# Moving the second norm of four tiles into the attention's last tile, choosing experts on logits, and a full-height second down product in a mixture-of-experts decoder layer

**Profile.** One profiled execution on the slowest core, in us unless ns is written; L12 is line 12 of the kernel. 1 busy time (PEld: TensorE's weight loads), 2 busy tenths in 40 slices (PEclk: granted clock), 3 DMA queues, 4 the chain that ended last, 5 costly groups with the idle time before them and its releaser, 6 DMA issues.

```text
span 985.8 us, 18497 instructions
## 1 busy us (share of the span) xinstructions
PE 896.3 (91%) x5206; PEld 555.4 (56%) x5207; DVE 503.7 (51%) x1287; ACT 397.9 (40%) x786; POOL 250.7 (25%) x482
## 2 busy tenths in 40 slices
PE   4599999879999999997879992999999999999986
PEld 2376767554444444435556771666666666577764
DVE  6176666547878888855654341322222222236664
ACT  1133333246676767675332230233333333322221
POOL 2043434301111111112116576000000000057772
PEclk7799999889999999997899996999999999999998
DMA  4656666571332343200002222132322323233331
GB/s 118 155 142 165 151 168 147 140 150 46 88 87 61 70 87 87 47 3 0 2 7 85 74 104 99 33 96 85 96 89 92 95 86 96 74 92 96 107 107 43
DMA packets 94483, 88.01 MB, mean 89 GB/s; under 512 B 12700, under 2 KB 83052, under 8 KB 94444
## 3 DMA queue, kind: packets, MB, share of 16 engines
q1 hardware_dynamic: 60512, 48.00, 19.6%
q10 hardware_dynamic: 27596, 22.21, 8.0%
q0 software_dynamic: 6336, 17.31, 5.5%
HBM read 51.04 MB, written 36.04 MB: 88 GB/s over the span
## 4 chain that ended last, share of the span: by engine, by line
PE 73%; POOL 9%; DVE 7%; issue 5%; ACT 4%; ACTq 2%; DMA 0%; SPq 0%; POOLq 0%; DVEq 0%
PE bank L1042 10%; PE bank L1057 9%; PE bank L858 7%; PE bank L974 7%; PE bank L846 6%; PE bank L785 6%; POOL spare L637 5%; POOL back L648 3%; PE bank L1049 3%; PE bank L736 3%; PE bank L689 3%; PE bank L991 2%; PE bank L1036 2%; PE bank L743 2%; PE bank L725 2%
## 5 line engine op out<-in xcount | busy, mean ns | idle before, releaser
L1400 DVE TENSOR_REDUCE nmax<-bank 128x2 f32<-128x512 f32 x256 | 164.3, 686 | 50.1 <-PE bank L785 48.6
L974 PE MATMUL bank<-w13T,aT_all 128*128 128x352 f32 x448 | 158.2, 478 | 0.0
L1200 ACT ACTIVATE arena<-bank 128x1024 f32<-128x1024 f32 x128 | 126.8, 1015 | 12.8 <-PE bank L846 12.8
L648 POOL DMA_INDIRECT back<-y_rows,slot_i x66 | 67.1, 1017 | 252.6 <-DMA y_rows<-yg 233.8
L1042 PE MATMUL bank<-w13T,xgT 128*128 x324 | 110.0, 462 | 0.1
L1057 PE MATMUL bank<-w2T,hidT 128*128 (+1 forms) x324 | 99.0, 404 | 0.5 <-ACT hidT L1285 0.5
L974 PEld LDWEIGHTS bank<-w13T,aT_all 128*128 128x128 f32 x448 | 82.6, 197 | 28.5 <-issue 3.3
L1237 ACT ACTIVATE dsilu<-bank 128x176 f32<-128x176 f32 x112 | 35.6, 318 | 154.0 <-PE bank L974 153.8
L785 PE MATMUL bank<-ks,qs 128*128 128x256 bf16 x512 | 79.7, 276 | 1.4 <-DVE nmax L1400 0.9
L1057 PEld LDWEIGHTS bank<-w2T,hidT 128*128 128x128 f32 (+1 forms) x324 | 54.5, 187 | 44.6 <-issue 27.6
L858 PE MATMUL bank<-arena,vs 128*32 128x256 f32 x1024 | 77.9, 389 | 0.8 <-ACT arena L1200 0.7
(11 more groups left out here) (181 smaller groups left out, 1301.9 us busy)
## 6 DMA issues: line engine op xcount, KB each, us to landing
xg<-spare SPq DMA_DIRECT2D x81, 128.0 KB, 2.1
y_rows<-yg ACTq DMA_DIRECT2D x81, 128.0 KB, 1.8
spare<-w2T SPq DMA_DIRECT2D x64, 128.0 KB, 2.3
qs<-spare SPq DMA_DIRECT2D x32, 256.0 KB, 4.3
spare<-w2T SPq DMA_DIRECT2D x64, 96.0 KB, 3.8
ks<-spare SPq DMA_DIRECT2D x32, 192.0 KB, 3.4
aT_all<-in_L_ffn_w ACTq DMA_DIRECT2D x16, 352.0 KB
w2T<-in_ctx SPq DMA_DIRECT2D x32, 64.0 KB, 3.1
```

The source lines that it names most:

```text
L648: pool.indirect_dma_start(out=back[t % 3][:, k, :], out_offset=None, in_=y_rows[:, :], in_offset=bass.IndirectOffsetOnAxis(ap=slot_i[:, n: ...
L974: mm = pe.matmul(bUp[n % 3], aT_all[:, t, c, :], w13T[:, 2 * m + h, c, :], start=(c == 0), stop=(c == DC - 1))
L1200: act.activation(prob2[:, k, :, :, :].rearrange("p c h q -> p (c h q)"), sT[k % 2][:, :], ACT.Exp, scale=SCALE).then_inc(s_ex, 1)
L1400: dve.tensor_reduce(nmax2[b][:, :, h % 2, h // 2], sS[h % 2][:, :].rearrange("p (c f) -> p c f", c=DC), AX.X, ALU.max, negate=True).then_i ...
```

**Timings so far.**

| what | value |
|---|---|
| time, median of 3 runs | 987.89 us (987.19 to 989.39) |
| profiled execution, its own time | 987.51 us |
| span of the profiled execution | 985.8 us |
| mean granted clock of TensorE | 0.956 |
| TensorE (PE) busy | 896.3 us, 91% |
| VectorE (DVE) busy | 503.7 us, 51% |
| ScalarE (ACT) busy | 397.9 us, 40% |
| GpSimd (POOL) busy | 250.7 us, 25% |
| PE busy from 450 to 520 us | 56.57 of 70 us |
| PE busy from 520 to 590 us | 68.26 of 70 us |
| PE busy from 590 to 620 us | 11.94 of 30 us |
| PE busy from 640 to 900 us | 259.22 of 260 us |

**Task.**

```python
x = layernorm(x + self_attention(x, Wq, Wk, Wv, Wo))
x = layernorm(x + gamma * cross_attention(x, ctx, ctx))        # 8 heads
scores = softmax(x @ gate_w.T)                                 # 16 experts
topk_w, topk_ids = top_k(scores, 6)
topk_w = topk_w / (topk_w.sum(-1) + 1e-20)
combine = einsum('tk,tke->te', topk_w, one_hot(topk_ids, 16))
for w13_e, w2_e, c_e in experts:                               # inner width 176
    g, u = split(x @ w13_e.T)
    out += c_e * ((silu(g) * u) @ w2_e.T)
out += swiglu(x, sw13, sw2)                                    # shared expert, inner width 352
return layernorm(x + out)
```

**Modification.** The second norm of tiles 0 to 3 and the transposes of three of them are moved into the cross-attention's last tile. The result of the cross-attention is written in the order of the rows at once, so that the copy that ordered it (`order_back`) goes away. Experts are chosen by the largest logits, in smaller batches, and the exponentials and shares are worked out later for all tiles together. The dense tasks of the first 13 tiles are interleaved with the norm of tiles 4 to 12 in a new order, the slots are computed earlier in the sequence of tasks, and the late norms stand elsewhere between the scatters. The second down product of a sorted block uses all 128 rows; the rows of the hidden block beyond 176 are zero.

```diff
-BATCH = ((0, 4), (4, 8), (8, TS), (TS, TS + NF), (TS + NF, T))
 EARLY = TS + NF
-FIRST = (EARLY - 2) // 2
+HEAD = 4
+BATCH = ((0, 4), (4, 6), (6, 8), (8, 10), (10, TS), (TS, EARLY), (EARLY, T))
+ROWS = ((0, 4), (4, 8), (8, TS))
+FIRST = (EARLY - HEAD + 1) // 2
...
+        score = sb("score", [P, T, E + 8])
+        esum = sb("esum", [P, T])
...
+        def x2_bank(t):
+            return (b1, b2)[t // 2][:, t % 2 * D:(t % 2 + 1) * D] if t < HEAD else b0[:, 0:D]
...
-            for t in range(EARLY):
+            for t in range(HEAD):
+                rstd_norm2(t)
+            waits(pool, (s_on, B + 1))
+            for p in range(2):
+                pool.memset(dhid[p][:, I:R1], 0.0).then_inc(s_pad, 1)
+            for p in range(3):
+                pool.memset(hid[p][:, I:], 0.0).then_inc(s_pad, 1)
+            for t in range(HEAD, EARLY):
                 rstd_norm2(t)
             for t in range(TS):
                 scatter(t)
-                if EARLY + t < T:
-                    rstd_norm2(EARLY + t)
+                if t % 2 and EARLY + t // 2 < T:
+                    rstd_norm2(EARLY + t // 2)
...
+            def turn_back(t):
+                pe.wait_ge(s_on, NB * t + NB + 1)
+                if t == 0:
+                    pe.wait_ge(s_n2T, B)
+                else:
+                    pe.wait_ge(s_l3, 3 * (t - 1) + 1)
+                for c in range(DC):
+                    mm = pe.transpose(b7[:, c * P:(c + 1) * P], aT_all[:, t, c, :], ident[:, :])
+                mm.then_inc(s_bk, 1)
+
+            def prepare(t):
+                pe.wait_ge(s_x2, t + 1)
+                if t == 0:
+                    pe.wait_ge(s_mx, H * B + 2)
+                if t > HEAD:
+                    pe.wait_ge(s_x2T, t)
+                to = x2_bank(t)
+                for c in range(DC):
+                    mm = pe.transpose(to[:, c * P:(c + 1) * P], x1_all[:, t, c * P:(c + 1) * P], ident[:, :])
+                mm.then_inc(s_x2p, 1)
+
             def step2(t, p, left, i):
 
                 p1, p2 = (p + 1) % 3, (p + 2) % 3
+                ending = isinstance(t, int) and t == T - 1
...
+                    if ending and b == 1:
+                        turn_back(2)
                     pair_scores_T(u, b, 3, p)
+                    if ending and b == 1:
+                        prepare(0)
                     weigh2(u, b, 0, 0, p)
                     ahead(4, 5)
                     if left and b == 0:
                         pe.wait_ge(s_n2T, u + 2)
                         turn_values(t + 1, p1, i + (p + 1) // 3)
                     weigh2(u, b, 0, 1, p)
+                    if ending:
+                        turn_back((0, 3)[b])
+                        if b == 1:
+                            prepare(1)
                     weigh2(u, b, 1, 0, p)
                     ahead(6, 7)
                     weigh2(u, b, 1, 1, p)
                     if following:
                         pair_scores_T(u + 1, 1 - b, 0, p1 if b else p)
+                    if ending:
+                        if b == 0:
+                            turn_back(1)
+                        else:
+                            prepare(2)
...
+            prepare(3)
+            turn_back(4)
+            pe.wait_ge(s_on, B + 1)
+            for t in range(HEAD):
+                route(t)
+            for q in range(FIRST):
+                a = HEAD + 2 * q
+                up(q, 0)
+                if q >= 1:
+                    route(a - 1)
+                if a + 1 < EARLY:
+                    turn_back(a + 1)
+                if q >= 1:
+                    turn_hid(q - 1)
+                if q == FIRST - 1:
+                    prefix()
+                up(q, 1)
+                prepare(a)
+                if a + 2 < EARLY:
+                    turn_back(a + 2)
+                if q >= 1:
+                    down(q - 1)
+                if q < FIRST - 1:
+                    route(a)
+                if a + 1 < EARLY:
+                    prepare(a + 1)
...
-                if q in (FIRST + 3, FIRST + 6):
-                    turn_back(EARLY + (q - FIRST) // 3)
-                if q in (FIRST + 5, FIRST + 8, FIRST + 11):
-                    prepare(EARLY + (q - FIRST - 5) // 3)
-                if q in (FIRST + 6, FIRST + 9, FIRST + 12):
-                    if q == FIRST + 6:
-                        pe.wait_ge(s_placed, 1)
-                    route(EARLY + (q - FIRST - 6) // 3)
-                if q == FIRST + 15:
+                    pe.wait_ge(s_placed, 1)
+                    route(EARLY - 1)
+                if q in (FIRST, FIRST + 3, FIRST + 7):
+                    turn_back(EARLY + (q - FIRST + 1) // 4)
+                if q in (FIRST + 7, FIRST + 11, FIRST + 15):
+                    prepare(EARLY + (q - FIRST - 7) // 4)
+                if q in (FIRST + 8, FIRST + 12, FIRST + 16):
+                    route(EARLY + (q - FIRST - 8) // 4)
+                if q == FIRST + 17:
...
-                for k, m in ((0, P), (1, I - P)):
-                    mm = pe.matmul(eY[p % 2], hidT[p % 3][0:m, k, :],
-                                   w2T[0:m, :, :].rearrange("p e d -> p (e d)")[:, bass.ds(at + k * D, D)],
+                for k in range(2):
+                    mm = pe.matmul(eY[p % 2], hidT[p % 3][:, k, :],
+                                   w2T[:, :, :].rearrange("p e d -> p (e d)")[:, bass.ds(at + k * D, D)],
...
-            def order_back(t):
-                act.wait_ge(s_on, NB * t + NB + 1)
-                if t >= 2:
-                    act.wait_ge(s_bk, t - 1)
-                act.copy(aT[t % 2][:, :, :].rearrange("p c (b e h) -> p (c b) e h", b=NB, h=NPAIR),
-                         aT_of(t).rearrange("p c (b h e) -> p (c b) e h", b=NB, h=NPAIR)).then_inc(s_aT, 1)
...
+            def prepare_pair(t):
+                act.wait_ge(s_x2p, t + 2)
+                act.copy(aT_all[:, t:t + 2].rearrange("p t c n -> p (t c n)"), (b1, b2)[t // 2][:, :]).then_inc(s_x2T, 2)
...
+            def score_exp(s, e, n):
+                act.wait_ge(s_best, n)
+                act.activation(score[:, s:e, :], score[:, s:e, :], ACT.Exp).then_inc(s_exp, 1)
...
-                dve.tensor_tensor(aT_of(t)[:, :, b * S:(b + 1) * S].rearrange("p c (n d) -> p c n d", n=H), sums[:, :, :, 0:HD],
-                                  rec2[:, :].rearrange("p (c n) -> p c n", c=DC).unsqueeze(3).to_broadcast([P, DC, H, HD]),
-                                  ALU.mult).then_inc(s_on, 1)
+                dve.tensor_tensor(aT_of(t)[:, :, b * S:(b + 1) * S].rearrange("p c (r d h) -> p c h r d", r=2, d=HD),
+                                  sums[:, :, :, 0:HD].rearrange("p c (h r) d -> p c h r d", r=2),
+                                  rec2[:, :].rearrange("p (c h r) -> p c h r", c=DC, r=2).unsqueeze(4).to_broadcast(
+                                      [P, DC, NPAIR, 2, HD]), ALU.mult).then_inc(s_on, 1)
...
+                    if isinstance(t, int) and t == T - 1:
+                        if b == 0:
+                            dve.wait_ge(s_gam, 16)
+                            norm2_sums(0)
+                            norm2_sums(1)
+                        else:
+                            norm2_scale(0)
+                            norm2_sums(2)
+                            norm2_scale(1)
+                            norm2_sums(3)
+                            norm2_scale(2)
...
+            def route_look(b):
+
                 s, e = BATCH[b]
                 n = e - s
                 dve.wait_ge(s_lg, e)
-                rt.link(dve, dve.tensor_reduce(top[:, 0:n], logits(b), AX.X, ALU.max))
-                dve.tensor_tensor(score[:, 0:n, :], logits(b), top[:, 0:n].unsqueeze(2).to_broadcast([P, n, E]),
+                for i in range(n - 1):
+                    rt.did(dve.max(out=best[:, s + i, :], in_=logits(b)[:, i, :]))
+                rt.link(dve, dve.max(out=best[:, e - 1, :], in_=logits(b)[:, n - 1, :]))
+                for i in range(n):
+                    rt.did(dve.max_index(out=which_i[:, i, :], in_max=best[:, s + i, :], in_values=logits(b)[:, i, :]))
+                dve.tensor_tensor(score[:, s:e, 0:E], logits(b), best[:, s:e, 0:1].to_broadcast([P, n, E]),
                                   ALU.subtract).then_inc(s_sub, 1)
-
-            def route_pick(b):
-
+                dve.wait_ge(s_sub, b + 1)
+
+            def route_mark(b):
...
+            def lower_best(s, e):
+                dve.tensor_tensor(score[:, s:e, E:E + 8], best[:, s:e, :], best[:, s:e, 0:1].to_broadcast([P, e - s, 8]),
+                                  ALU.subtract).then_inc(s_best, 1)
...
+            norm2_scale(3)
+            norm2_sums(4)
+            for q in range(FIRST):
+                a = HEAD + 2 * q
+                if q >= 2:
+                    add_up(q - 2)
+                if q == FIRST - 1:
+                    route_look(q)
+                    route_mark(q)
+                gate(q, 0)
+                norm2_scale(a)
```

(209 more changed lines are left out.)

1 line of the change is left out of this document (removed).

**Forecast.** GpSimd's scatter was taken to bound the stretch between attention and sorted blocks, TensorE the sorted blocks. Gains of 28 and 18 us summed to 46 us, giving 942 us, range 928 to 960.

**After the run.** New time over old: 0.9516, so faster.

The kernel after takes 940.14 us (median of 4 runs, 938.87 to 942.52) against 988.14 us of the kernel before beside it; the ratio is 0.9516 with a 95% interval of 0.9491 to 0.9541. The profiled execution took 938.93 us, with a span of 937.2 us. The predicted 942 us lies 2 us above the median.

A forecast was written before the change was run, and what follows sets the result against it.

The forecast's parts named there:

- first term: Between attention and sorted blocks: slots about 22 us sooner, last scatter at 580 us, sorted blocks gain 28 us.
- The second term: In the sorted blocks: second down product at full height saves 0.2 to 0.25 us in each of 81 blocks, 18 us.
- The danger that the prediction named: Attention's end: norms and transposes stall TensorE, strided write slows 32 passes, slots no earlier, height worth nothing; 992 us.

**Why the time was forecast well although both terms were off.**

The main cause of the gain of 48 us is that GpSimd's chain of 66 scatters ends 34.0 us earlier, and the sorted blocks begin 33.9 us earlier with it. The second cause is the full height of the second down product in the sorted blocks, 13.9 us.

The prediction said that between the attention and the sorted blocks the scatters set the pace, not TensorE. This held. In the kernel before, the last scatter starts at 608.8 us and the first sorted product 20.8 us later; in the changed kernel it is 574.8 and 20.9 us later, and between 20.5 and 22.0 us in six variants. With nothing changed but GpSimd's part of the norms of the last three tiles, put back where it held GpSimd up for 10.4 us, the kernel took 950.64 us instead of 940.14, while TensorE's own work and order stayed the same: its wait for the norm behind the last scatter grew from 6.3 to 17.0 us.

The prediction's first term, the earlier sorted blocks, was too small: 28 us forecast, 33.9 measured. Its reasons for the earlier slots were the four tiles normed inside the attention's last tile, the copy that falls away and the shorter choice of experts. The first is borne out. The place of the count and the slots in the order of tasks, which it did not name, is worth 8.3 us, and the exponentials taken out of the choice of experts are worth 1.7 us in the new order, within the spread of the runs. Three parts of this term:

- The first scatter was put at 491 us and started at 488.8, 25.5 us earlier than the 514.3 of the kernel before. Taking the norm and transposes of four tiles out of the attention's last tile again made the first scatter 10.3 us later and the kernel 8.8 us slower; the granted clock from 446 to 490 us was then 0.77 instead of 0.88, so a part of this may be the clock's. The last tile does not pay for them: its last write starts at 446.9 us with this work inside and at 446.3 without. Putting the count, base and slots back to their old places in the order of tasks made the first scatter come 8.3 us later behind the attention. Putting three exponentials back into the choice of experts made it 1.7 us later, which is within the spread of the runs. If these effects add up, some 6 us are left for the copy on ScalarE that fell away, the smaller batches and the order of norms and tasks, and for the clock, which was 0.81 from 446 to 490 us in the kernel before; these were not separated.
- The scatters were expected to run from 491 to 580 us, that is 83 us for the scatters themselves and 6 more, and took 86.0. A scatter still takes 0.96 us and 0.3 to the next. What fell away is 8.87 us in which GpSimd stood for sums that VectorE made later than GpSimd's order asked for them.
- TensorE was to wait some 10 us for the end of the scatters, and waited 6.3; in the kernel before it was 18.1. It waits for a final norm that GpSimd computes behind the last scatter, and not for the sorted rows: their first loads land by about 580 us, and the sorted blocks begin at 595.7 us, behind the dense tasks that were left. A place for that norm ahead of the scatters' end might win back up to these 6.3 us, as an estimate; no run tried it.

The second term was too large: 18 us for 81 sorted blocks forecast, 13.9 measured. With the second product put back to 48 rows the kernel took 953.68 us, 13.5 us more, so the mechanism is shown. The saving in an ordinary block was slightly larger than the 0.2 to 0.25 us forecast: 2.83 us became 2.57. What the sum left out is the turn of TensorE's loop, every six blocks. In the kernel before, the two blocks at a turn took some 0.27 us more than two ordinary ones; now it is 0.7 us. With 12 blocks in a turn half of these gaps went away and the sorted products took 210.6 us instead of 215.5. So 0.26 us in each of 81 blocks would be 21 us, 7 more than measured; twelve turns at some 0.43 us each are 5 of these, a cost that the slower product had hidden, and the other 2 us were not traced.

The two misses, 5.9 us too little and 4.1 us too much, nearly cancel; the forecast of 942 us owes its closeness to 940.14 in part to that.

The danger that the prediction named, that the work put into the attention's end and the strided write of its result slow the attention, did not come about. The strided write of the attention's result did become slower, 389 ns instead of 290 for each of 32 writes, but VectorE had this time: from the first of these writes to the last it is 216.1 us and was 215.6.

The Trainium skill states, on the page "TensorEngine Tiling (Array Packing)", section "Key Properties", that a change of the tiling mode drains TensorE. The traces would fit this: loads of 48 rows waited 0.33 us and the load of 128 rows behind them too, while those of 112 rows in the dense tasks show no idle time. That 48 rows make such a change of mode and 112 rows none is shown by no run here; the runs show the wait and its price, not its mechanism.

**What to carry to other kernels.**

An engine that does little but issue transfers can be the bound while another looks 90% busy: look for the one long wait that ends the stretch, follow it to the engine whose last item released it, and then look for the idle times inside that engine's run, since its order may ask for data before they exist. Ask too whether what is waited for needs to stand behind that run at all. When a busy loop body is made shorter, look at its turn: a fixed cost there that the slower body had hidden comes to light. A short last piece of a contraction can cost more than a full one, if its height makes the array wait before and behind it; rows padded with zeros take away the wait.

**What the runs showed of the hardware that was not expected.**

- A product of 48 rows among products of 128 rows is no slower by itself (376 ns at least and 379 in the median where half of the products have 48 rows, 379 where none has), but their weight load and the one behind it each waited 0.33 us, and a block took 0.26 us more. Of the 112 weight loads of 112 rows in the dense tasks, none has idle time.
- The turn of TensorE's loop costs 0.7 us where the body leaves no room, once every 6 blocks, or once every 12 where a turn holds 12. The Trainium skill says, on the page "Runtime: NRT & Kernel Launch", section "Instruction fetch mechanics", that a taken branch to a place outside the fetched window has to fetch it by DMA. No run here shows this at a turn: the two queues of instructions moved 21 and 18 packets with twelve turns and 22 and 18 with six. What the engine does in the turn stays open.
- The granted clock behind the attention differs between executions of the same code. TensorE was busy 14.58 of 16 us from 430 to 446 us in the kernel after and 14.59 in the variant with the longer loop, at full clock in both; then the clock fell to 0.50, that is the lower level of 1.2 GHz, from 450 to 455 us in the kernel after, and in the variant it was 0.98 there and 0.68 from 455 to 460. From 446 to 490 us it is 0.88 and 0.96 in the mean. The variant's first scatter came 3.4 us earlier.
